# State-space step reordered, decay rows masked by addition on GpSimd, six exponentials on ScalarE

## What was changed

The decay matrix is made in another way. Before, ScalarE took six relus of 128 columns (sums against a column, so that exponents never rise above zero) and one exponential over all 768, and `cbt` had been masked to the causal triangle by GpSimd in `state_inputs`. Now a constant `later` holds 0 or -1e30; GpSimd adds it to the rows of the diagonal blocks, two additions per step, and ScalarE takes six exponentials with a bias; the mask of `cbt` is gone. Three things are moved in the step: on TensorE the decayed product stands ahead of `statistics` and `project`; on VectorE `hf` stands ahead of the product with `cbt`; on ScalarE the high part of `hf` and its square come one step later, just behind the convolution's first tap, and the two halves of the exponentials stand around the two tanhs.

```diff
@@ state_inputs
-                    sp.wait_ge(masked, 2 * (g + 1))
+                    sp.wait_ge(out_ok, 4 * (g + 1))
...
-                def causal(g, r):
-                    pool.wait_ge(out_ok, 4 * (g + 1))
-                    for c in (0, S):
-                        pool.tensor_tensor(cbt[:, r, :, c:c + P], cbt[:, r, :, c:c + P],
-                                           tri[:, 0, :].unsqueeze(1).broadcast_to([P, 4, P]),
-                                           ALU.mult).then_inc(masked, 1)
...
@@ state_space, TensorE's step
-                    u = stats(g, s, first)
-                    if u is not None:
-                        statistics(NS * G if tail else k, u)
-                    for u, i in tiles(TILES, g, s, first):
-                        project(g, u, s, i)
                     if known(first, s, 2) and not (tail and s >= 2):
...
                         mm.then_inc(y_ok, 1)
+                    u = stats(g, s, first)
+                    if u is not None:
+                        statistics(NS * G if tail else k, u)
+                    for u, i in tiles(TILES, g, s, first):
+                        project(g, u, s, i)
@@ ScalarE
+                def decay(g1, s1, b):
+                    j1, q1 = head(g1, s1), s1 // HPG
+                    t = q1 * NT + 2 * b
+                    at = (2 * b + 1) * P
+                    o = lm[:, s1 % 2, b, 0:P]
+                    act.activation(o, o, ACT.Exp, bias=sh.ncs[:, bass.ds(j1, 1), t]).then_inc(exp_ok, 1)
+                    act.activation(lm[:, s1 % 2, b, P:S], csl[:, s1 % 4, at:at + P], ACT.Exp,
+                                   bias=sh.rest[:, bass.ds(j1, 1), t // 2]).then_inc(exp_ok, 1)
+                    o = lm[:, s1 % 2, b, S:TRI]
+                    act.activation(o, o, ACT.Exp, bias=sh.ncs[:, bass.ds(j1, 1), t + 1]).then_inc(exp_ok, 1)
...
+                    if known(first, s, 3) and not (tail and s >= 3):
+                        g3, s3 = back(g, s, 3, NS)
+                        act.wait_ge(h_ok, k - 2)
...
+                        act.activation(h_hi[:, s3 // HPG, s3 % HPG, :], hf[:, s3 % 2, :], ACT.Copy).then_inc(hhi_ok, 1)
...
+                            act.activation(sq[:, :], hf[:, s3 % 2, :], ACT.Square).then_inc(sq_ok, 1)
+                    if prev1:
+                        act.wait_ge(later_ok, 2 * k - 1)
+                        decay(g1, s1, 0)
                     if not tail:
                         act.wait_ge(conv_ok, 3 * (k + 1))
...
                         act.activation(xs[:, s % 4, :], cb[:, :], ACT.Tanh).then_inc(tanh_ok, 1)
...
                         act.activation(sg[:, s1 % 2, :], b_gate[:, :], ACT.Tanh, scale=0.5).then_inc(gtanh_ok, 1)
-                        for b in range(2):
...
-                                act.activation(lm[:, s1 % 2, b, c * P:(c + 1) * P], csl[:, s1 % 4, at:at + P],
-                                               ACT.Relu, bias=col, scale=-1.0).then_inc(fall_ok, 1)
-                        act.wait_ge(fall_ok, NFALL * k)
-                        m = lm[:, s1 % 2, :, :].rearrange("p b c -> p (b c)")
-                        act.activation(m, m, ACT.Exp, scale=-1.0).then_inc(exp_ok, 1)
+                        act.wait_ge(later_ok, 2 * k)
+                        decay(g1, s1, 1)
@@ GpSimd's step, ahead of its splits
+                    if known(first, s, 1) and not (tail and s >= 1):
+                        g1, s1 = back(g, s, 1, NS)
+                        pool.wait_ge(csl_ld[s1 % 4], 16 * (NS // 4 * g1 + s1 // 4 + 1))
+                        if known(first, s, 3):
+                            pool.wait_ge(y_ok, k - 2)
+                        for b in range(2):
+                            pool.tensor_tensor(
+                                lm[:, s1 % 2, b, :].rearrange("p (l c) -> p l c", c=P)[:, 0::2, :],
+                                csl[:, s1 % 4, b * S:(b + 1) * S].rearrange("p (l c) -> p l c", c=P),
+                                sh.later[:, :].unsqueeze(1).broadcast_to([P, 2, P]), ALU.add).then_inc(later_ok, 1)
@@ VectorE's step
-                    if prev1:
-                        dve.wait_ge(exp_ok, k)
-                        m = lm[:, s1 % 2, :, :].rearrange("p b c -> p (b c)")
-                        dve.tensor_tensor(m, m, cbt[:, s1, :], ALU.mult).then_inc(m_ok, 1)
                     if known(first, s, 2) and not (tail and s >= 2):
...
                         dve.tensor_tensor(hf[:, s2 % 2, :], hf[:, s2 % 2, :], sg[:, s2 % 2, :],
                                           ALU.mult).then_inc(h_ok, 1)
+                    if prev1:
+                        dve.wait_ge(exp_ok, NEXP * k)
+                        m = lm[:, s1 % 2, :, :].rearrange("p b c -> p (b c)")
+                        dve.tensor_tensor(m, m, cbt[:, s1, :], ALU.mult).then_inc(m_ok, 1)
```

More of the change, by code:

```diff
@@ L34 @@
 LN_EPS = 1e-5
+NEVER = -1e30
 def after(eng, sem, value):
@@ L71, in _ @@
             pool.memset(sh.neghalf[:, :], -0.5).then_inc(s_set, 1)
-            pool.wait_ge(s_set, 3)
+            pool.memset(sh.later[:, :], 0.0).then_inc(s_set, 1)
+            pool.wait_ge(s_set, 4)
             pool.affine_select(out=sh.ident[:, :], in_=sh.ident[:, :], compare_op=ALU.not_equal, fill=1.0,
                                base=0, pattern=[[-1, P]], channel_multiplier=1).then_inc(s_sel, 1)
+            pool.affine_select(out=sh.later[:, :], in_=sh.later[:, :], compare_op=ALU.is_ge, fill=NEVER,
+                               base=0, pattern=[[1, P]], channel_multiplier=-1).then_inc(s_sel, 1)
         @block.sync
@@ L307, in state_inputs @@
         cst_ok, col_ok, cs_st = sh.sem(n + "cumsum_turned"), sh.sem(n + "cumsum_columns"), sh.sem(n + "cumsum_stored")
-        masked = sh.sem(n + "product_masked")
         acc_ld = sh.sem(n + "rows_loaded")
@@ L394, in _ @@
                                    base=0, pattern=[[-1, P]], channel_multiplier=1).then_inc(tri_ok, 1)
-                def causal(g, r):
-                    pool.wait_ge(out_ok, 4 * (g + 1))
-                    for c in (0, S):
-                        pool.tensor_tensor(cbt[:, r, :, c:c + P], cbt[:, r, :, c:c + P],
-                                           tri[:, 0, :].unsqueeze(1).broadcast_to([P, 4, P]),
-                                           ALU.mult).then_inc(masked, 1)
                 low(1, 1)
                 low(2, 0)
-                pool.wait_ge(tri_ok, 3)
-                causal(0, 0)
                 low(3, 1)
-                causal(1, 1)
                 with pool.Fori(2, G // 2) as pair:
@@ L411, in _ @@
                         low(2 * pair + r, r)
-                        causal(2 * pair + r - 2, r)
-                for r in range(2):
-                    causal(G - 2 + r, r)
             @block.tensor
@@ L604, in body @@
                             dve.wait_ge(cst_ok, 2)
[L605 to L609, removed]
+                            dve.tensor_scalar(sh.ncs[:, :, :].rearrange("p h t -> p t h"),
+                                              tokens(b_ccs[:, 0:HT * H]), -1.0, None, ALU.mult).then_inc(col_ok, 1)
+                            dve.tensor_copy(sh.rest[:, :, :].rearrange("p h t -> p t h"),
+                                            tokens(b_rest[:, 0:HT // 2 * H])).then_inc(col_ok, 1)
                 prepare.normalise(dve)
@@ L697, in state_space @@
         turn_ok, xt_ok = sem("turned_ready"), sem("xt_ready")
-        fall_ok, exp_ok, m_ok = sem("exponents_ready"), sem("exp_ready"), sem("m_ready")
-        NFALL = 6
+        later_ok, exp_ok, m_ok = sem("later_tokens_masked"), sem("exp_ready"), sem("m_ready")
+        NEXP = 6
         y_ok, skip_ok, h_ok = sem("y_ready"), sem("y_skip_ready"), sem("h_ready")
@@ L759, in load_decay @@
                     if not first:
-                        sp.wait_ge(fall_ok, NFALL * (NS * g + s - 3))
+                        sp.wait_ge(exp_ok, NEXP * (NS * g + s - 3))
                     at = placed(sp, head(g, s))
@@ L893, in split @@
                         act.activation(o_hi[:, t, :], raw[:, slot, :], ACT.Copy).then_inc(hi_ok, 1)
+                def decay(g1, s1, b):
[8 more added lines that the diff above has]
+                    act.activation(o, o, ACT.Exp, bias=sh.ncs[:, bass.ds(j1, 1), t + 1]).then_inc(exp_ok, 1)
                 def step(g, s, first=False, last=False, tail=False):
                     k = NS * g + s
+                    prev1 = known(first, s, 1) and not (tail and s >= 1)
+                    g1, s1 = back(g, s, 1, NS)
                     if not tail:
@@ L906, in step @@
                                        scale=sh.convp[:, bass.ds(j, 1), CTAPS - 1]).then_inc(tap_ok, 1)
+                    if known(first, s, 3) and not (tail and s >= 3):
+                        g3, s3 = back(g, s, 3, NS)
+                        act.wait_ge(h_ok, k - 2)
+                        if s3 % HPG == 0 and not first:
+                            act.wait_ge(out_ok, NT * (NQ * g3 + s3 // HPG - 1))
```

(19 more changed lines are left out.)

## The computation

```python
gate, hbc, dt = split(x @ in_proj_w.T)
X, B, C = split(silu(causal_conv(hbc) + conv_b))
dt = softplus(dt + dt_bias)
cs = cumsum(-exp(A_log) * dt)                     # along the sequence, per head
L = exp(cs[l] - cs[s]) where s <= l, else 0       # decay between two tokens
y = einsum(C[l], B[s], L[l, s], dt * X[s]) + D * X
h = y * silu(gate)
out = (norm_w * h * rsqrt(mean(h * h over a group) + eps)) @ out_proj_w.T
```

## Where the time went without the edit

| | |
|---|---|
| median of 3 runs | 2426.41 us (2426.35 to 2427.81) |
| profiled execution, own time | 2432.57 us |
| profiled execution, span | 2430.7 us |
| TensorE busy, whole span | 2122.3 us (87%) |
| VectorE, ScalarE, GpSimd busy | 1593.6, 1304.1, 1002.4 us |
| 400 to 600 us (state-space): TensorE, VectorE, ScalarE, GpSimd busy | 192.28, 136.00, 117.71, 86.53 us |
| the same stretch: granted TensorE clock | 0.97 of full |

### One profiled run, no edit

How to read it: one execution, slowest core, us unless ns; L and a number is a source line. 1 busy time by engine, 2 the same in 40 slices (tenths; PEclk the granted TensorE clock), 3 DMA queues, 4 the chain that set the end, 5 groups by cost and what they waited for, 6 DMA issues and landing times. The chain is left out here.

```text
span 2430.7 us, 32818 instructions
## 1 busy us (share of the span) xinstructions
PE 2122.3 (87%) x9864; PEld 1602.1 (66%) x9864; DVE 1593.6 (66%) x2305; ACT 1304.1 (54%) x2597; POOL 1002.4 (41%) x777
## 2 busy tenths in 40 slices
PE   6967999999999986986899999999985788889598
PEld 4855777777777864774777778777774333333477
DVE  5855666666666755783666666666763887785553
ACT  3535565565565542553655655665661577776332
POOL 1332443443453531232434434543533555662433
PEclk9989999999999997998899999999997789898799
DMA  3233121132121102323211212311212534441523
GB/s 110 87 111 92 49 70 55 47 90 88 52 73 48 52 23 97 124 82 130 74 53 48 76 52 85 90 56 42 75 31 72 141 96 117 110 105 50 160 87 104
DMA packets 179896, 194.62 MB, mean 80 GB/s; under 512 B 11680, under 2 KB 118304, under 8 KB 179808
## 3 DMA queue, kind: packets, MB, share of 16 engines
q1 hardware_dynamic: 179808, 193.56, 27.4%
HBM read 163.90 MB, written 29.62 MB: 80 GB/s over the span
## 5 line engine op out<-in xcount | busy, mean ns | idle before, releaser
L1017 DVE SCALAR_TENSOR_TENSOR s_cb<-s_b_hs,convp,s_cb 128x510 f32<-128x510 f32 (+2 forms) x384 | 286.7, 747 | 256.8 <-ACT s_cb L904 239.1
L976 POOL TENSOR_TENSOR s_h_lo<-s_hf,s_h_hi 128x512 fp32r<-128x512 f32 x128 | 164.9, 1288 | 398.6 <-ACT s_h_hi L942 398.6
L961 POOL TENSOR_TENSOR s_w_lo<-s_raw,s_w_hi 128x512 fp32r<-128x512 f32 x128 | 187.9, 1488 | 238.1 <-ACT s_w_hi L884 238.1
L1052 DVE TENSOR_TENSOR s_lm<-s_lm,s_cbt 128x768 f32<-128x768 f32 x128 | 122.7, 959 | 220.5 <-ACT s_lm L932 220.5
L910 ACT ACTIVATE s_xs<-s_cb 128x512 f32<-128x512 f32 x128 | 80.9, 632 | 321.7 <-DVE s_cb L1017 321.7
L942 ACT ACTIVATE s_h_hi<-s_hf 128x512 fp32r<-128x512 f32 x128 | 80.7, 631 | 244.9 <-DVE s_hf L1066 244.9
L1399 DVE TENSOR_REDUCE x_mx<-x_b_s 128x1 f32<-128x512 f32 x256 | 162.9, 660 | 63.0 <-PE x_b_s L1271 62.6
L241 PE MATMUL s_b_hs<-x_hi,s_w_hi 128*128 128x512 f32 x512 | 161.6, 440 | 29.7 <-POOL s_w_lo L961 29.2
L928 ACT ACTIVATE s_lm<-s_csl,cs 128x128 f32<-128x128 f32 x512 | 187.3, 390 | 0.0
L819 PE MATMUL s_b_out<-s_o_hi,s_h_hi 128*128 128x512 f32 x512 | 150.6, 418 | 32.3 <-DVE acc L1005 31.9
L961 POOL TENSOR_TENSOR s_o_lo<-s_raw,s_o_hi 128x512 fp32r<-128x512 f32 x64 | 95.8, 1503 | 188.7 <-ACT s_o_hi L893 188.7
(11 more groups left out here) (174 smaller groups left out, 5088.9 us busy)
## 6 DMA issues: line engine op xcount, KB each, us to landing
s_raw<-in_winT SPq DMA_DIRECT2D x128, 256.0 KB, 4.2
s_csl<-decay_rows SPq DMA_DIRECT2D x128, 256.0 KB, 3.7
s_raw<-in_woutT SPq DMA_DIRECT2D x64, 256.0 KB, 4.0
cbt_rows<-b_cbt SPq DMA_DIRECT2D x16, 768.0 KB, 3.5
s_cbt<-cbt_rows SPq DMA_DIRECT2D x32, 384.0 KB, 6.1
x_raw_q<-query_rows SPq DMA_DIRECT2D x48, 256.0 KB, 5.3
x_raw_k<-in_ctx SPq DMA_DIRECT2D x48, 256.0 KB, 5.4
b_raw<-in_winT SPq DMA_DIRECT2D x32, 256.0 KB, 4.2
```

The source lines that it names most:

```text
L961: pool.tensor_tensor(w, src, hi.bitcast(F32), ALU.subtract).then_inc(lo_ok, 1)
L976: pool.tensor_tensor(h_lo[:, s2 // HPG, s2 % HPG, :], hf[:, s2 % 2, :], h_hi[:, s2 // HPG, s2 % HPG, :].bitcast(F32), ALU.subtract).then_i ...
L1017: dve.scalar_tensor_tensor(out=o, in0=two(b_hs[s % 2][:, :])[:, :, 0:S - d], scalar=sh.convp[:, bass.ds(j, 1), CTAPS - 1 - d], in1=o, op0= ...
L1052: dve.tensor_tensor(m, m, cbt[:, s1, :], ALU.mult).then_inc(m_ok, 1)
```

## Forecast, written ahead of the run

TensorE was taken to bound the two state-space stages. 2426 us less 19 us (1.2 us at s=2 for 16 groups), with nothing for s=6, gave about 2407 us, range 2372 to 2436; faster 0.67, same 0.12, slower 0.21.

## Timing with the edit

Run time stayed within half a per cent, up by 0.33%.

The changed kernel takes 2435.69 us (median of 13 runs, 2431.6 to 2439.13) against 2426.41 us (13 runs) before: 1.0033 times the time, 95% interval 1.0024 to 1.0041. By that ratio it is slower by about 8 us (9 between the medians), where 19 us less were forecast. The profiled execution has a span of 2432.9 us at a granted clock of 0.929, before 2430.7 us at 0.93.

A forecast was written before the change was run, and what follows sets the result against it.

The forecast's parts named there:

- its wait for the sums of squares: TensorE's steady wait in the state-space stages, at s=2 and s=6: about 1.65 us each, 32 waits, some 53 us.
- the wait there is filled: At s=2 the decayed product and output projection fill TensorE's wait: 1.2 of 1.45 us for 16 groups, 19 us.
- At s=6 nothing is won: Idle time moves behind the sums; the variance comes near the next input product's present start; gain nothing, half clock stays.
- The additions stand behind the low part and the square sum of an earlier head: In GpSimd's queue, row additions follow work of 1.29 and 1.28 us; the variance comes about a microsecond later.
- The delay reaches TensorE through the gate's tanh: ScalarE's tanh stands behind three exponentials needing the additions; by that chain the variance comes about a microsecond later.
- The strongest way to the other side: GpSimd's splits and low parts delay s=6's variance 2.5 us, about 0.5 us stalls in most others: 2450 us; slower 0.21.
- The mask products dropped from the stage before are off TensorE's path: In the stage before the state-space step, dropping GpSimd's mask products was given no gain in the sum.

## Looking back

### Why the prediction was wrong

The main cause, shown by moving them: GpSimd's two row additions stood too late in its queue. Made one step earlier, ahead of the weight splits, they let the same kernel run in 2254.8 us in place of 2435.7; without them it takes 2256.6 us. So their place costs about 180 us, which ate the roughly 170 us by which the rest of the change is faster than before. The net is +9 us.

The forecast was a gain of 19 us and the time rose. That it still came out within 30 us of the forecast, and at the edge of the stated range (2372 to 2436 us), is luck: two terms of 170 to 180 us nearly cancel, and of both the sum had only its 19 us. What makes up the 170 us was taken apart only for TensorE's new order and the dropped mask products.

Point by point, where s=0 to s=7 are the steps of a group, and a step lasts from its first input product to that of the next:

- *TensorE bounds, and its wait for the sums of squares is what can be won.* The first half is right, and so is s=2: the wait there is filled, and that step fell by 1.58 us (1.2 forecast), 22 us over the run. But it was not the only wait to be won. TensorE's wait for VectorE's add of the output tile, at s=0 above all, stood in the trace of before with 5.3 us in 8 waits from 250 to 800 us, and the prediction left it out; with the additions early it is gone, and s=0 takes 12.73 us where it took 14.21 before.
- *At s=6 nothing is won: the idle time moves behind the sums, to the variance, and the half clock stays.* Right: the step took 11.62 us before and 11.63 after, with a wait of 2.69 us for the variance where 2.03 us stood before the sums. Mis-sized: the half clock had fallen in part on the decayed product and now falls on the input product of s=7, which is counted in the next step, 1.28 us longer (15 us in all, 0 forecast).
- *The additions stand behind the low part and the square sum of an earlier head, so ScalarE's tanh and VectorE's gate product come about a microsecond later.* The mechanism was right, and here is the step that failed: I followed the late gate product to one waiter alone, the variance, and took the other steps as untouched. VectorE's later operations are late with it, among them the add of the output tile made at s=7, for which TensorE's next tile at s=0 waits. At s=7 the delay was also larger than in the step that I priced, as the additions stand behind four weight splits and the root too: in one group the add ended 6.49 us behind the start of the input product of s=0, before 3.45 us. In the mean of 14 groups it was 6.85 us, before 4.15. The step s=0 went from 14.21 to 18.63 us, +62 us over the run, where nothing was forecast. With this one add ahead of the product with cbt the kernel took 2393.0 us, 43 us less than the changed one.
- *The delay reaches TensorE through the gate's tanh.* That is one of two routes. With the tanhs put ahead of the exponentials, s=6 and s=7 were cured and s=0 only in part (17.01 us, 2330.0 us in all): the late additions also reach the add through the exponentials and the product with cbt.
- *The strongest way to the other side: a later variance at s=6 and half a microsecond in most steps.* GpSimd's splits as the cause were right, the place was wrong: most steps kept 10.0 us, and the loss lay at s=0. Nor does its 2450 us follow from its terms: 2.5 us in 16 steps (or 1.5, if the first microsecond is free) and half a microsecond in more than half of the other 112 make 52 to 68 us on top of 2407, not 43.
- *The mask products dropped from the stage before are off TensorE's path.* Wrong: putting them back costs 10 us. Two things can be read there: the last store of the stage stood behind the last of them, and VectorE's product (`b_bc`) beside them ran at 948 ns in the mean, 691 without, and at 946 with them put back. Which of the two TensorE waited for was not taken apart. First before, then after, groups of VectorE, 16 to 175 us:

```profile
L575 DVE SCALAR_TENSOR_TENSOR b_bc<-b_bc,b_cb 128x512 f32<-128x512 f32 x32 | 30.2, 948 | 0.0
```

```profile
L565 DVE SCALAR_TENSOR_TENSOR b_bc<-b_bc,b_cb 128x512 f32<-128x512 f32 x32 | 22.1, 691 | 0.1
```

- *Not in the sum at all:* the first group of each half (83 to 75 us) and the end of each stage, from its last input product to its last matmul (59 to 49 us), 36 us together. The end is due to TensorE's order: with the old order back it took 57.6 and 59.6 us, and the whole kernel 2484.1 us. For the first group no run isolated a cause; with the old order it stayed at 73 to 74 us.

The Trainium skill, page "PSUM — Partial Sum Buffer", section "Engine vs sequencer instructions", says that the queues of ScalarE, VectorE and GpSimd are strictly first in, first out. By that rule an addition whose rows have long landed still stands behind a split that waits for ScalarE; the trace agrees: at 711.68 us the additions started only after 8.98 us of splits, root, low part and square sum that had begun at 702.70, and the first of these splits had waited 3.67 us for ScalarE.

### What to carry to other kernels

When work is given to an engine with idle time, ask where in its queue it stands and what stands ahead of it, in the step with the most work on that engine, not in an average one; two additions of 0.73 us, on an engine that was busy 300 of 550 us, cost 180 us by their place. When an operation comes later, list everything behind it on the next engine, and who waits for each: here the first waiter cost 15 us in all, one step on, and the second, with three operations between, 62 us. A software-pipelined step can often make such an input one step ahead of its use, which costs a little order and no buffer here.

### What the runs showed of the hardware

Idle time on TensorE costs more than itself: in the group shown, behind waits of 2.69 and 3.22 us, the next four matmuls of 512 columns took 2.04 and 2.07 us in place of 1.18, at a granted clock of 0.50, the lower of its two levels (1.2 of 2.4 GHz). Not every wait does this: with the add moved ahead, waits of 2.01 to 2.29 us were followed by four matmuls in 1.20 to 1.27 us, and with the tanhs ahead of the exponentials three of five waits of 3.2 us by 2.07 and two by 1.21 to 1.26. With GpSimd's additions made a step earlier these waits went, the granted clock of the stretch from 250 to 800 us rose from 0.94 to 1.00, and 181 us came back where 46 to 76 had been expected.

VectorE's product with cbt (both inputs in SBUF) takes 0.95 us alone and up to 2.05 us beside GpSimd, while the operations of 506 to 512 columns that read PSUM kept 0.67 to 0.75 us. Which engine began first decided it here: in the changed kernel all 42 products that began while a weight split ran took 2.02 to 2.05 us and the other 86 took 0.95 to 0.96, and in the kernel before all 44 beside which a split began later took 0.96. The Trainium skill, page "SBUF — State Buffer", section "Who interferes with whom", has it that a VectorE instruction with two SBUF inputs contends with a GpSimd instruction that reads SBUF; the trace agrees, with 1.1 us lost. Where the add had time to spare this cost nothing: in the two fastest kernels the mean was 1.42 and 1.45 us. In the changed kernel it is part of the add's lateness at s=7, by an amount that no run measured alone.
